# A transformer block on one core: nine score units of the last group over three PSUM slots, and the feed-forward front moved behind them

### Which function is being tuned?

```
q, k, v = heads of layernorm(x) @ q_proj, k_proj, v_proj      # 16 heads of 8
attn    = softmax(where(causal, q k^T / sqrt(8), -inf))       # b h 1024 1024
x       = x + o_proj(attn v)
xn      = layernorm(x)
shared  = (silu(xn @ shared_gate) * (xn @ shared_up)) @ shared_down
probs   = softmax(xn @ router);  coef = probs where among the top 2, else 0
routed  = sum_e coef_e * ((silu(xn @ gate_e) * (xn @ up_e)) @ down_e)
out     = x + routed + shared
```

### What does the change do?

In the last group, E0 to E8 go over all three slots; from E9 on the units alternate between slots 0 and 1. The output projection of chunk 0 moves from ahead of E2 to ahead of E9 and waits for the exponential of E8, which held slot 2. The turn moves from ahead of E9 to ahead of E13, the router from E12 to E15, the second output projection from E15 to E17, and the turn of the coefficients from ahead of E19 to between the last two value pieces (V6.0 and V7.0). On GpSimd the root of the variance and the second normalisation move from ahead of the masks of k = 1 to ahead of those of k = 4, and the split of the coefficients moves from ahead of the masks of k = 6 to behind all masks. On ScalarE the copy of the turned chunk moves from ahead of E10 to ahead of E14, the router's exponential from ahead of E14 to ahead of E17.

```diff
-        FRONTS = {2: 0, 9: 1, 12: 2, 15: 3, EXPS - 1: 4}
+        THREE = 9
+        FRONTS = {THREE: 0, 13: 1, 15: 2, 17: 3}
...
-        LAST_JOBS = [("exp", e, e % 2) for e in range(EXPS)]
+        LAST_JOBS = [("exp", e, e % SLOTS if e < THREE else (e - THREE) % 2) for e in range(EXPS)]
...
                         if last and g == G - 1:
-                            if k == 1:
+                            if k == 4:
                                 invert_std(0)
                                 normalise_o(1, 1, 1)
-                            elif k == 6:
-                                split_coef(0)
...
             attention(B - 1, True)
+            split_coef(0)
...
-                            if last and g == G - 1 and number == 10:
+                            if last and g == G - 1 and number == 14:
                                 copy_xn2_t(0, 0)
-                            if last and g == G - 1 and number == 14:
+                            if last and g == G - 1 and number == 17:
                                 exp_logits(0)
...
                     pe.wait_ge(max_taken, TAKEN)
-                    pe.wait_ge(exp_done, EXPS + (NG - 1) * EXPS)
+                    pe.wait_ge(exp_done, EXPS + (NG - 1) * EXPS + THREE)
                     o_project(0)
...
-            for _, which, _ in CARRIED:
+            for at, (_, which, _) in enumerate(CARRIED):
                 value_piece(NG - 1, G - 1, *which)
+                if at == 1:
+                    front(4)
```

### Where does the old version spend its time?

How to read it: one execution, slowest core, us unless ns; L and a number is a source line. 1 busy time by engine, 2 the same in 40 slices (tenths; PEclk the granted TensorE clock), 3 DMA queues, 4 the chain that set the end, 5 groups by cost and what they waited for, 6 DMA issues and landing times.

```text
span 652.0 us, 13043 instructions
## 1 busy us (share of the span) xinstructions
PE 597.5 (92%) x4436; PEld 305.2 (47%) x4436; DVE 506.0 (78%) x768; ACT 383.3 (59%) x469; POOL 159.7 (24%) x340
## 2 busy tenths in 40 slices
PE   1976889999999999999999999699988799999997
PEld 0543434444444444444444534244433366666665
DVE  7857978888888888888888888588862287777774
ACT  1441056777777767777677677467768645444441
POOL 8250012222221322222222222121314211111110
PEclk9996569999999999999999999899999999999999
DMA  8399400330312303213033031200051013111001
GB/s 205 129 314 250 86 1 7 73 72 13 76 36 44 78 5 74 60 22 76 13 66 75 8 74 43 48 5 10 14 167 43 10 31 103 45 45 46 14 16 33
DMA packets 32514, 41.28 MB, mean 63 GB/s; under 512 B 6352, under 2 KB 21584, under 8 KB 32400
## 3 DMA queue, kind: packets, MB, share of 16 engines
q1 hardware_dynamic: 32464, 40.59, 25.1%
HBM read 25.10 MB, written 15.47 MB: 62 GB/s over the span
## 4 chain that ended last, share of the span: by engine, by line
PE 76%; DVE 11%; ACT 4%; issue 3%; DMA 3%; SPq 1%; POOL 1%; POOLq 0%; DVEq 0%; ACTq 0%
PE ps L788 30%; PE ps L827 22%; DVE max_parts L1092 7%; PE ps L971 5%; PE ps L973 5%; PE ps L983 5%; PE ps L811 4%; ACT probs_long L696 3%; DMA k_parts<-qk_split 2%; DVE xn L1044 1%; PE ps L866 1%; PE ps L965 1%; PE ps L882 1%; DVE qk_split L1051 1%; DMA x_all<-L_attn_X 1%
## 5 line engine op out<-in xcount | busy, mean ns | idle before, releaser
L1092 DVE TENSOR_REDUCE max_parts<-ps 128x2 f32<-128x1024 f32 (+4 forms) x320 | 350.7, 1116 | 61.7 <-PE ps L788 47.7
L696 ACT ACTIVATE probs_long<-ps 128x1024 f32<-128x1024 f32 (+2 forms) x288 | 269.1, 953 | 142.4 <-PE ps L788 140.7
L788 PE MATMUL ps<-k_ext,q_ext 62*128 62x128 f32 (+3 forms) x1152 | 154.2, 341 | 13.0 <-ACT probs_long L696 4.9
L788 PE MATMUL ps<-q_ext,k_ext 64*128 64x512 f32 (+3 forms) x768 | 149.7, 416 | 11.9 <-DVE max_parts L1092 7.9
L601 POOL TENSOR_SCALAR_AFFINE_SELECT probs_long<-probs_long 128x256 f32<-128x256 f32 x192 | 77.0, 409 | 324.1 <-ACT probs_long L696 324.0
L827 PE MATMUL ps<-probs_long,v_ext 128*32 128x512 f32 (+3 forms) x1280 | 149.0, 538 | 0.4 <-POOL probs_long L601 0.4
L788 PEld LDWEIGHTS ps<-k_ext,q_ext 62*128 62x128 f32 x1152 | 100.1, 199 | 75.6 <-ACT probs_long L696 29.5
L788 PEld LDWEIGHTS ps<-q_ext,k_ext 64*128 64x128 f32 x768 | 67.7, 187 | 138.5 <-DVE max_parts L1092 79.3
L722 ACT ACTIVATE silu<-ps 128x512 f32<-128x512 f32 x40 | 23.9, 597 | 52.8 <-PE ps L973 52.8
L983 PEld LDWEIGHTS ps<-down_w,act 128*128 128x128 f32 x320 | 40.4, 192 | 8.5 <-issue 7.7
L983 PE MATMUL ps<-down_w,act 128*128 128x128 f32 x320 | 42.7, 276 | 0.1
(11 more groups left out here) (92 smaller groups left out, 390.0 us busy)
## 6 DMA issues: line engine op xcount, KB each, us to landing
q_ext<-q_parts SPq DMA_DIRECT2D x64, 128.0 KB, 3.5
k_ext<-k_parts SPq DMA_DIRECT2D x64, 128.0 KB, 3.8
q_parts<-qk_split SPq DMA_DIRECT2D x8, 512.0 KB, 2.8
k_parts<-qk_split SPq DMA_DIRECT2D x8, 512.0 KB, 3.8
x_all<-L_attn_X SPq DMA_DIRECT2D x8, 256.0 KB, 4.6
o_dram<-o_sb SPq DMA_DIRECT2D x64, 32.0 KB
o_in<-o_dram SPq DMA_DIRECT2D x8, 256.0 KB, 3.1
linv_in<-linv_dram SPq DMA_DIRECT2D x8, 256.0 KB, 3.5
```

The source lines that it names most:

```text
L696: nc.scalar.activation(heads.rearrange("p (s r) n -> p r s n", r=PAIR), slot_banks(slot, len(pairs) * (hi - lo)) .rearrange("p r (s n) -> ...
L788: mm = nc.tensor.matmul(ps[:, to:to + hi - lo], left_of[rows, g, s, left_at * P:(left_at + 1) * P], right_of[rows, g, s, lo:hi], start=sta ...
L1092: return nc.vector.tensor_reduce(to, scores, axis=AX.X, op=ALU.max)
```

### How fast was the old version?

| what | value |
|---|---|
| time, median of 3 runs | 653.2 us (652.83 to 653.45) |
| profiled execution, its own time and its span | 653.7 us, 652.0 us |
| PE, DVE, ACT, POOL busy over the span | 92%, 78%, 59%, 24% |
| chain that ended last: PE, DVE, ACT | 76%, 11%, 4% |
| exponentials (L696, probs_long), mean | 953 ns |
| masks of a diagonal pair (L601), mean | 409 ns |
| score matmuls of 512 columns (L788), mean | 416 ns |
| value matmuls (L827), mean of all forms | 538 ns |

### What happened to the run time?

Change in run time: +1.8%.

The kernel after takes 665.67 us (median of 6 runs, 661.77 to 667.75) against 653.33 us (median of 6, 651.95 to 654.46): a ratio of 1.0181, interval 1.0146 to 1.0217 (the quotient of the two medians is 1.0189, inside it). The change makes it slower, by 12.34 us, more than twice what was forecast. The profiled execution took 666.96 us, its span is 665.2 us.

The account below looks back on a forecast made before the run. TensorE and ScalarE exchanging units in the last group set the end. The late root put the turn near 509 us; 9.7 us to V5.0, then the tail, put the first feed-forward matmul 4.9 us later: 658.0 us, range 655.6 to 660.0.

Parts of the forecast that it names:

- The hole on ScalarE closes: ScalarE, last group: its 1.22 us hole goes, three slots feed it through E8, ending near 500.3 us, some 1.5 us sooner.
- The output projection of the first 512 tokens waits for E8, the root of the variance on GpSimd for E11's masks, and the turn comes near 509 us: Last group: projection ends near 501.5 us, root starts near 505.8, turn near 509; TensorE stands some 4 us.
- The order of work makes the first feed-forward matmul 4.9 us later: End of last group: first feed-forward matmul moves from 517.95 to about 522.9 us, 4.9 us later.
- From the turn, 9.7 us of TensorE work to V5.0 (a value piece near the group's end), and everything behind the group keeps its length: TensorE behind the turn: 9.7 us of work to V5.0; the parts after the last group keep their lengths.
- The other side: the front's waits are hidden, and the time is 651.2 us: Last group: variance and turn arrive as TensorE does, only the old holes go, 651.2 us; faster had chance 0.05.

### Why was the prediction wrong?

The prediction was 658.0 us (655.6 to 660.0), slower than before; measured were 665.67 against 653.33 us. The main cause is TensorE's pause ahead of the turn (the transpose of the first normalised chunk): 4.08 us in which it waited for a normalisation that the new order brings late. The pause and the late front cost 5.1 us, which the prediction had; the granted clock, which fell behind the pause and again at the group's end, cost the other 7.2 us (5.5 behind the pause, 1.6 behind the group's end), for which the prediction had no term. E0 to E19 below are the last group's units of scores and their exponentials.

- *The hole on ScalarE closes.* Right: the wait of 1.22 us behind E1 is gone, and E0 to E8 run nearly without a break, to 500.24 us when the 0.96 us by which the group began later are taken off (forecast: near 500.3, though its terms add up to 500.4). Right behind E8 ScalarE then waited 1.70 us for E9, which stands behind the projection on TensorE: with the 0.96 us taken off, E9's exponential began at 501.9 us, as it did before, so the gain was gone there.
- *The output projection of the first 512 tokens waits for E8, the root of the variance on GpSimd for E11's masks, and the turn comes near 509 us.* Right. With the 0.96 us by which the group began later taken off, the projection ended at 501.47 us (forecast: near 501.5), the root began at 505.88 (505.8), and the turn at 509.03 us (near 509). TensorE stood for 4.08 us (some 4). With the root one tile of masks earlier the pause shrank from 4.08 to 2.40 us, so its place on GpSimd sets part of it; with two slots instead of three the pause was 4.08 us again, so the move of the front makes it, not the third slot (that kernel took 663.62 us).
- *The order of work makes the first feed-forward matmul 4.9 us later.* Right in size, at full clock. With every hole from E9 on filled by matmuls that nothing waits for, the clock held, the stretch from V6.0 (the second of the carried value pieces) to the first feed-forward matmul took 31.39 us against 26.30 before, so 5.09 us more, and the kernel took 658.15 us.
- *From the turn, 9.7 us of TensorE work to V5.0 (a value piece near the group's end), and everything behind the group keeps its length.* This step failed: the work from the turn to the end of V5.0 took 15.2 us instead of 9.7, and 9.5 us with the clock held by the fillings. The forecast took the durations of the kernel before, measured at a granted clock of 1.00, for work that stands behind a pause. In the kernel after, the clock was 0.50, the 1.2 GHz level, from the turn on for 13 us: a value piece took 1.93 us instead of 1.06, the router 1.88 instead of 1.06, and turn to feed-forward 19.53 us instead of 14.01 with the pause filled. That is 5.5 us more. At the start of the feed-forward part the clock was at 0.57 over 4 us, and the part took 135.68 us instead of 134.05: 1.6 us more. 5.1 + 5.5 + 1.6 is the 12.2 us that the traces differ by behind V6.0.
- *Is the pause the cause of the first fall?* Two runs say so from either side. Filling nothing but the pause kept the clock at 1.00 over the 13 us behind the turn, and the kernel took 661.79 us. And the kernel before, with only the root made late, got a pause of 5.01 us, a clock of 0.52 over the next 5.9 us, and took 660.59 us, where the trace of the kernel before shows 1.00 from 490 us to the end. A pause is not the only thing that brings the clock down, though: with two slots it fell at the group's start too, behind holes of 1.20, 0.46 and 0.65 us.
- *The second fall.* With only the pause filled, the clock fell near 523.5 us, behind holes of 0.86 and 1.33 us and ahead of a last one of 0.92 us, and the feed-forward part took 136.8 us. With all three filled too, the clock held and it was 133.91 us.
- *The other side: the front's waits are hidden, and the time is 651.2 us.* They were not: the turn waited 4.08 us. For the 2.0 us that this way would gain the prediction showed no sum, and no run tests it.

The Trainium skill, page "TensorE: Matmul & The Clock Gate", section "What's actually happening", describes the half rate as the default and activity of the array as what lifts it. The traces agree in part: the clock fell behind idle time, and with the idle time filled by 31 matmuls of no use it stayed at 1.00 (2.4 GHz) and the kernel was 7.5 us faster (665.67 to 658.15 us). But behind the pause of 4.08 us the clock stayed at 0.50 (1.2 GHz) for 13 us in which the rows show TensorE busy all the time, so here being busy did not lift it at once.

What stays open: the worth of the third slot alone, since the run with two slots had lost clock at the group's start as well; and which holes it takes for the second fall, as like ones did not bring it in every trace.

### What carries over to other kernels?

A wait on TensorE can cost its own length and then, where the granted clock falls behind it, the slower run of the work that follows: here 5.1 us of late work came with 7.2 us of half clock. So before a piece is moved to a fixed place in TensorE's order, work out when its input arrives through the other engines' orders. If a pause is left (2.4 to 5.0 us in these kernels), fill it with matmuls into a free PSUM bank; units of the kernel's own put ahead of it may do better, which no run here tried. When work behind a wait is priced, look at the clock at which its duration was measured.

### What did the runs show of the hardware?

- The clock fell with pauses of 2.40, 4.08 and 5.01 us, and behind them the half clock lasted some 3.4, 13 and 6 us; in the run with two slots it lasted 16 us behind another pause of 4.08 us. So its length does not follow the pause's. In both traces with 4.08 us the rows show TensorE busy in all of that time. With the pause of 2.40 us the clock came down only some 0.8 us after TensorE had taken up work again.
- Nearly the same holes at the group's end brought the clock down in some traces and not in others. Holes of 0.77 and 1.03 us left it at 1.00 in the kernel before; with the same order of TensorE's work and only the root late, holes of 0.77 and 1.02 us were followed by 0.64 over 4.7 us. It held behind 1.47 and 0.92 us in the run with two slots, and fell behind 0.86 and 1.33 us in the one with the pause filled.
- The start of the last group wandered between 490.8 and 493.3 us (V6.0) in kernels with the same work up to there. The clock's rise early in the kernel went with it for the most part: from 90 to 100 us 0.69 was granted after and 0.64 in the run that began its last group last (493.3 us), 0.77 and 0.78 in the two that began it first (490.8 and 490.9 us); the kernel before, with 0.84, lay between them (491.65 us). The page "TensorE: Matmul & The Clock Gate" of the Trainium skill, section "What's actually happening", says that the point of the switch varies between runs of one kernel. These traces show it varying too, but between kernels that are alike up to there, one trace of each. So stretches within a trace tell more here than single times.
